# Two attentions of a four-layer network: row maxima taken 24 heads ahead, projections in halves, another order of loads

## The edit

The maxima of a batch are taken one per head, 24 heads ahead of that batch's scores: in turn b the heads 0 to 7 take batch b+1's heads 8 to 15, and the heads 8 to 15 take batch b+2's heads 0 to 7. The transposes of the maxima move from head 11 to head 8 and their split from head 11 to head 9. The projections k, q, v and y are each computed in two halves at two neighbouring heads, and all fills get other heads. In the masked attention the masks of batches 0 and 1 are loaded at the start, and later ones in another order. In the negative turns the statistics and the normalisation stand at the start of the turn. The ones of the key stacks are written by ScalarE, one slot at a time, instead of by one memset on VectorE.

```diff
 
 FILL_BANK = {"xnT": 1, "outs0": 0, "outs1": 1, "k": 0, "oT": 1, "q": 0, "y": 1, "v": 0, "maxima": 1, "bias": 1}
 AHEAD = {"xnT": 3, "outs0": -1, "outs1": -1, "k": 3, "oT": -1, "q": 3, "y": -1, "v": 1, "maxima": 1}
-FILLS_AT = {0: ("xnT",), 1: ("outs0", "outs1"), 2: ("k",), 3: ("oT",), 4: ("q",), 5: ("y",), 6: ("v",), 9: ("bias",),
-            11: ("maxima",)}
-
-MAXIMA_AT = {0: 1, 1: 1, 2: 1, 3: 1, 4: 1, 5: 1, 6: 2, 7: 2, 8: 2, 9: 2, 10: 2}
+FILLS_AT = {0: (("xnT", None),), 1: (("k", 0),), 2: (("k", 1),), 3: (("outs0", None), ("outs1", None)), 4: (("q", 0),),
+            5: (("q", 1),), 6: (("oT", None),), 8: (("maxima", None),), 9: (("v", 0), ("bias", None)), 10: (("v", 1),),
+            11: (("y", 0),), 12: (("y", 1),)}
+
+MAXIMA_LEAD = 24
 
 
 def has(b, ahead):
...
 
 def fills_at(b, h, biased):
 
-    for what in FILLS_AT.get(h, ()):
+    for what, half in FILLS_AT.get(h, ()):
         if what == "bias":
             if biased and b == -2:
-                yield what
+                yield what, half
         elif has(b, AHEAD[what]):
-            yield what
+            yield what, half
+
+
+def maximum_at(b, h):
+
+    u, head = divmod(b * H + h + MAXIMA_LEAD, H)
+    return (u, head) if 0 <= u < B else None
 
 
 def fill_numbers(biased):
...
     count, number = [0, 0], {}
     for b in range(FIRST_TURN, B + 1):
         for h in range(H):
-            for what in fills_at(b, h, biased):
-                count[FILL_BANK[what]] += 1
-                number[b, what] = count[FILL_BANK[what]]
+            for what, half in fills_at(b, h, biased):
+                if half != 1:
+                    count[FILL_BANK[what]] += 1
+                    number[b, what] = count[FILL_BANK[what]]
     return number
 
 
...
                 sp.dma_start(bq[:], w["bq"]).then_inc(qk_in, 16)
                 sp.dma_start(bk[:], w["bk"]).then_inc(qk_in, 16)
             load(1)
+            if masked:
+                for u in range(2):
+                    sp.dma_start(mask[:, u], rows(mask_drams[0], u)).then_inc(mask_in[u], 16)
+                    sp.dma_start(maskT[:, u], rows(mask_drams[1], u)).then_inc(maskT_in[u], 16)
             sp.dma_start(wv[:], w["wv"]).then_inc(vo_in, 16)
             sp.dma_start(wo[:], w["wo"]).then_inc(vo_in, 16)
             if biased:
...
                 sp.dma_start(bo[:], w["bo"].broadcast_to([P, D])).then_inc(vo_in, 16)
             load(2)
             for b in turns:
-                if b >= FIRST_TURN + 1 and has(b, 6):
-                    load(b + 6)
                 if has(b, 2):
                     if has(b, -1):
                         group_done.wait(sp, b - 1, NG)
                     make_stack(b + 2)
-                if masked and has(b, 2):
-                    if has(b, 0):
-                        maximum_ready.wait(sp, b, H)
-                    sp.dma_start(mask[:, b % 2], rows(mask_drams[0], b + 2)).then_inc(mask_in[b % 2], 16)
-                if masked and has(b, 1):
-                    if has(b, -1):
-                        mask_added.wait(sp, b - 1, H)
+                if b >= FIRST_TURN + 1 and has(b, 6):
+                    load(b + 6)
+                if masked and has(b, -1) and has(b, 1):
+                    mask_added.wait(sp, b - 1, H)
                     sp.dma_start(maskT[:, (b + 1) % 2], rows(mask_drams[1], b + 1)).then_inc(maskT_in[(b + 1) % 2], 16)
                 if has(b, -1) and x_dst is not None:
                     sum_ready.wait(sp, b - 1, 1)
...
                         stacked_all = STACK_DMAS * 16 * ((b + 2) // STACKS + 1)
                         sp.wait_ge(stacked[(b + 2) % STACKS], stacked_all)
                     send_parts(b + 3)
+                if masked and has(b, 1) and has(b, 3):
+                    maximum_ready.wait(sp, b + 1, H)
+                    sp.dma_start(mask[:, (b + 3) % 2], rows(mask_drams[0], b + 3)).then_inc(mask_in[(b + 3) % 2], 16)
                 if has(b, 1):
                     stack_maxima(b + 1)
             if x_dst is not None:
...
                 pool.tensor_tensor(part[:, 2], left[:], part[:, 1], ALU.subtract).then_inc(parts_ready[k].sem, 1)
 
             for b in turns:
-                if masked and has(b, 1):
-                    scale_maskT(b + 1)
-                if masked and has(b, 2):
+                if masked and has(b, 0) and has(b, 2):
                     scale_mask(b + 2)
+                if b < 0 and has(b, 4):
+                    deviation(b + 4)
                 if has(b, 3):
                     split(b + 3, "k")
                     split(b + 3, "q")
-                if has(b, 4):
+                if masked and b in (FIRST_TURN + 1, FIRST_TURN + 2):
+                    scale_mask(b + 3)
+                    scale_maskT(b + 3)
+                if masked and has(b, -1) and has(b, 1):
+                    scale_maskT(b + 1)
+                if b >= 0 and has(b, 4):
                     deviation(b + 4)
 
         @block.tensor
...
                         last = pe.transpose(dst[:, k, t * P:(t + 1) * P], src[:, t, k * P:(k + 1) * P], ident[:])
                 return last
 
-            def fill(b, what):
+            def fill(b, what, half):
 
                 bank = FILL_BANK[what]
-                if number[b, what] > 1:
+                if half != 1 and number[b, what] > 1:
                     pe.wait_ge(drained[bank], number[b, what] - 1)
                 out = work(what)
                 if what == "xnT":
...
                     else:
                         wait_drain(pe, b, "xnT")
                         weight, act = wq, xnT
-                    for g in range(KC):
-                        for k in range(KC):
-                            last = pe.matmul(out[:, g, :], weight[:, k, g * P:(g + 1) * P], act[:, k, :],
-                                             start=(k == 0), stop=(k == KC - 1))
+                    for k in range(KC):
+                        last = pe.matmul(out[:, half, :], weight[:, k, half * P:(half + 1) * P], act[:, k, :],
+                                         start=(k == 0), stop=(k == KC - 1))
                 if what == "v":
-                    for t in range(TB):
-                        for k in range(KC):
-                            last = pe.matmul(out[:, t, :], cT[:, b + 1, k, t * P:(t + 1) * P], wv[:, k, :],
-                                             start=(k == 0), stop=(k == KC - 1))
+                    for k in range(KC):
+                        last = pe.matmul(out[:, half, :], cT[:, b + 1, k, half * P:(half + 1) * P], wv[:, k, :],
+                                         start=(k == 0), stop=(k == KC - 1))
                 if what in ("outs0", "outs1"):
 
                     o_unloaded.wait(pe, b - 1, 1)
...
                     for k in range(KC):
                         last = pe.matmul(out[:, 0, :], bv_wide[:, k, :], wo[:, k, :],
                                          start=(k == 0), stop=(k == KC - 1))
-                last.then_inc(filled[bank], 1)
+                if half != 0:
+                    last.then_inc(filled[bank], 1)
 
             def raw_scores(u, h):
 
...
                 if b == FIRST_TURN + 2:
                     pe.wait_ge(vo_in, 16 * (4 if biased else 2))
                 if b == 0:
-                    pe.wait_ge(ones_set, 2)
-                done = 0
+                    pe.wait_ge(va_ones, 1)
                 for h in range(H):
                     if has(b, 0) and h < H - 1:
                         scores(b, h + 1)
-                    for what in fills_at(b, h, biased):
-                        fill(b, what)
-                    for _ in range(MAXIMA_AT.get(h, 0)):
-                        if has(b, 1):
-                            raw_scores(b + 1, done)
-                        done += 1
+                    for what, half in fills_at(b, h, biased):
+                        fill(b, what, half)
+                    if maximum_at(b, h):
+                        raw_scores(*maximum_at(b, h))
                     if has(b, 0) and h and h % HG == 0:
                         weigh(b, h // HG - 1)
                 if has(b, 1):
-                    if b == -1:
-                        pe.wait_ge(ones_set, 2)
                     scores(b + 1, 0)
                 if has(b, 0):
                     weigh(b, NG - 1)
...
                     m_out.wait(act, b, 16)
                     act.activation(m_parts[:, 0, :], m_full[:], ACT.Copy).then_inc(m_first.sem, 1)
 
+            def set_ones(slot):
+                act.activation(stack["k"][STACK:STACK_M, slot],
+                               consts["ones_row"][STACK:STACK_M].unsqueeze(1).broadcast_to([PARTS, H, S]),
+                               ACT.Copy).then_inc(stack_ones, 1)
+
             def exponent(b, h):
                 if masked:
                     mask_added.wait(act, b, h + 1)
...
                 act.wait_ge(qk_in, 64)
                 act.activation(bqs[:], bq[:], ACT.Copy, scale=score_scale).then_inc(bias_scaled, 1)
```

(40 more changed lines are left out.)

## The computation

```python
# x: (8, 256, 256), ctx: (8, 256, 256); 16 heads of 16; layer 0 has a mask and no biases, layer 2 biases and no mask
xn = layernorm(x)
q, k, v = heads(xn @ Wq + bq), heads(ctx @ Wk + bk), heads(ctx @ Wv + bv)
s = einsum("bhqd,bhkd->bhqk", q, k) * scale - 1e9 * mask
o = softmax(s) @ v
x = x + tanh(gate) * (merge(o) @ Wo + bo)
```

## The kernel as it stood

| | before |
|---|---|
| median of 3 runs | 2118.38 us |
| the profiled execution | 2124.38 us, span 2122.5 us |
| TensorE matmul busy | 1513.0 us (71%) |
| VectorE busy | 825.8 us (39%) |
| ScalarE busy | 604.3 us (28%) |
| GpSimd busy | 479.4 us (23%) |
| first and last masked add of layer 0 start at | 80.5 and 354.5 us |
| first and last exponent of layer 2 start at | 1211.7 and 1449.8 us |

### One profiled run, no edit

How to read it: one execution, slowest core, us unless ns; L and a number is a source line. 1 busy time by engine, 2 the same in 40 slices (tenths; PEclk the granted TensorE clock), 3 DMA queues, 4 the chain that set the end, 5 groups by cost and what they waited for, 6 DMA issues and landing times. The chain is left out here.

```text
span 2122.5 us, 27369 instructions
## 1 busy us (share of the span) xinstructions
PE 1513.0 (71%) x9756; PEld 1113.7 (52%) x9764; DVE 825.8 (39%) x2177; ACT 604.3 (28%) x1280; POOL 479.4 (23%) x612
## 2 busy tenths in 40 slices
PE   3678776255558799999994577776699647448773
PEld 2344343123335555799993345445598635437662
DVE  3667674788746331111113444443200154430002
ACT  1244333122266111111111244433233244112221
POOL 3313100000138200011111322101122127413331
PEclk7678776566669699999997799886799968569997
DMA  5544320100161320098872734301799543157775
GB/s 151 117 82 88 65 46 1 60 1 0 58 210 61 139 119 8 24 348 314 320 278 95 144 68 91 69 10 40 249 345 335 197 134 73 41 164 238 247 252 184
DMA packets 136475, 290.08 MB, mean 137 GB/s; under 512 B 15235, under 2 KB 93925, under 8 KB 121189
## 3 DMA queue, kind: packets, MB, share of 16 engines
q1 hardware_dynamic: 128276, 266.31, 41.2%
q0 software_dynamic: 8064, 22.03, 3.1%
HBM read 253.71 MB, written 34.57 MB: 136 GB/s over the span
## 5 line engine op out<-in xcount | busy, mean ns | idle before, releaser
L1937 PE MATMUL f_ps_a<-f_xT,f_wup 128*128 128x128 f32 x2064 | 257.6, 281 | 0.9 <-ACT f_xT L2007 0.9
L1937 PEld LDWEIGHTS f_ps_a<-f_xT,f_wup 128*128 128x128 f32 x2064 | 248.3, 198 | 2.4 <-ACT f_xT L2007 1.7
L1950 PE MATMUL f_ps_y<-f_wdown,f_hT 128*128 128x256 f32 x1032 | 238.2, 381 | 3.3 <-issue 3.3
L1950 PEld LDWEIGHTS f_ps_y<-f_wdown,f_hT 128*128 128x128 f32 x1032 | 191.0, 192 | 26.3 <-issue 3.7
L1838 POOL DMA_INDIRECT y_rows<-f_y,f_row x84 | 82.9, 987 | 482.3 <-ACT f_y L2033 239.9
L435 PE MATMUL a_ps_t<-a_q_stack,a_k_stack 99*128 99x256 bf16 x512 | 118.2, 323 | 88.0 <-DMA a_q_stack<-m_parts 52.1
L435 PEld LDWEIGHTS a_ps_t<-a_q_stack,a_k_stack 99*128 99x128 bf16 x512 | 41.4, 106 | 162.5 <-DVE a_masked_s L598 49.8
L424 PE MATMUL a_ps_n<-a_k_stack,a_q_stack 96*128 96x256 bf16 x512 | 105.8, 304 | 26.5 <-DVE a_maxima L584 14.5
L588 DVE TENSOR_REDUCE a_maxima<-a_ps_n 128x2 f32<-128x512 f32 x128 | 82.3, 688 | 106.6 <-PE a_ps_n L424 105.3
L531 ACT ACTIVATE a_probs<-a_masked_s 128x512 f32<-128x512 f32 x128 | 80.0, 629 | 152.4 <-DVE a_masked_s L598 151.8
L584 DVE CUSTOM_DVE_ANT_0 a_junk<-a_ps_n,a_mask 128x256 f32<-128x256 f32 x256 | 94.6, 420 | 60.1 <-PE a_ps_n L424 60.1
(11 more groups left out here) (290 smaller groups left out, 2670.8 us busy)
## 6 DMA issues: line engine op xcount, KB each, us to landing
f_wup<-in_f_experts SPq DMA_DIRECT2D x44, 1024.0 KB, 8.0
f_wdown<-in_f_experts SPq DMA_DIRECT2D x23, 1028.0 KB, 6.5
f_wdown<-in_f_experts SPq DMA_DIRECT2D x23, 1024.0 KB, 5.0
f_wup<-in_f_experts SPq DMA_DIRECT2D x46, 512.0 KB, 8.6
f_wup<-in_f_experts SPq DMA_DIRECT2D x78, 256.0 KB, 4.3
f_wdown<-in_f_experts SPq DMA_DIRECT2D x39, 512.0 KB, 4.6
a_q_stack<-q_parts SPq DMA_DIRECT2D x96, 128.0 KB, 7.0
m_lb<-m_rows SPq DMA_DIRECT2D x8, 1024.0 KB, 6.1
```

Of the source, the lines that this page charges most:

```text
L1937: last = pe.matmul(bank[:, q % 2, f * P:(f + 1) * P], wup[:, i % sets, half, col:col + P], xT[:, i % 2, k, :], start=(k == 0), stop=(k == ...
L1950: last = pe.matmul(ps_y[:, v % 2, 0:D], hT[:, i % 2, f * P:(f + 1) * P], wdown[:, i % sets, f * D:(f + 1) * D], start=(f == 0), stop=(f == ...
```

## Measured

The kernel now needs 3.8% less time.

With the change the program takes 2035.63 us (median of 4 runs, 2032.97 to 2039.27) against 2118.62 before (4 runs): ratio 0.9617, 95% interval 0.9592 to 0.9643, so 83.0 us less. The profiled execution after took 2032.97 us, with a span of 2031.1 us.

The account below looks back on a forecast made before the run. The prediction took both attentions to be bound by their order of work, not by one full engine. Turns (70 us) and masked start-up (about 12) gave 2118 - 82 = 2036 us, taken as 2040, range 2008 to 2078 us.

Parts of the forecast that it names:

- the hidden trip: Both attentions: the maxima's transposes, split and trip through DRAM run under heads 8 to 15 instead of holding TensorE.
- The wait at the turn's end: End of each turn: TensorE stood until the maxima had landed, 92.5 us in 30 waits, start-ups included.
- unmasked turns: Unmasked attention: about half of the idle time won back, 5 us for each of 7 turns.
- What hides the trip: A batch's maxima are complete by head 7 of the turn before, so their trip runs under heads 8 to 15.
- The masked turns: Masked attention: about half of the idle time won back, 5 us for each of 7 turns.
- Halves, and one maximum per head: Both attentions: whole projections become halves and maxima come one per head instead of two; no separate size given.
- The start-ups: Masked: memset off VectorE's path, masks no longer holding GpSimd, about 12 us; unmasked: ScalarE's copies take back VectorE's gain, 0.
- The other side: A stack landing after head 8 stops TensorE's queue; 3 us more than is won in each of 16 turns gives 2166 us.
- The sum: Whole program: 70 us from the turns and about 12 from the masked start-up, 2118 - 82 = 2036 us.

## Looking back

### Why the prediction was right

The main cause of the 83.0 us is the lead of 24 heads: put alone into the kernel before, it took the program from 2116.25 to 2059.15 us, 57.1 us less by the medians, 40 to 62 by the 95% interval. In the unmasked attention, where it gives 42.9 us, it works mainly by taking away TensorE's wait for the trip of the maxima through DRAM. In the masked one, where it gives 16.0, that wait is the smaller part, and what the rest comes from was not parted. The prediction's mechanism, the hidden trip, held as the main one in the unmasked attention and not in the masked one; that the total came within 1 us of its sum is luck.

**The wait at the turn's end.** The prediction said that TensorE stands at a turn's end until the maxima have come back, and that the new order hides this. That held, for the unmasked attention. (The 92.5 us that it read for this wait count matmuls and weight loads, whose waits overlap. The matmuls alone stood for 52.1 us: 25.5 in the seven unmasked turns, 9.6 in the seven masked ones, and 17.0 before the first scores of the two attentions.) With the wait alone taken away, by giving each batch the maxima of the one before, the program took 34.3 us less, and 36.9 us went from the unmasked turns; the lead alone took 42.9 us from them. With the lead in the kernel before and the trip started at head 13, 36.3 of the 42.9 were missing again. A turn gained more than it had waited: 5.1 us for a wait of 3.7, since the granted clock over the turn went from 0.91 to 1.00 and the same matmuls took 22.65 us instead of 25.07. Before that wait, from 1294 to 1300 us, the granted clock was 1.00; in the 2.41 us behind it, while TensorE was busy all the time, it was 0.50, the lower of the clock's two levels (1.2 and 2.4 GHz). The two matmuls of the batch's first scores took 0.61 us there, and 0.38 us in the changed kernel, where no wait stands before them.

The Trainium skill, "DMA: Bandwidth & Descriptors", section "Rules for kernel authors", advises to issue a transfer early, compute, and wait for it late, so that its fixed cost overlaps. This trace agrees, at the unmasked turn's end: before, the store took 1.55 us and the load 2.42 us from issue to the step that waited for them; after, the store still takes 1.53 us, and what changed is that TensorE's 3.80 us of standing still became none.

**What hides the trip.** The prediction put it down to the maxima being complete by head 7, so that the chain can start at head 8. That is only half of it: with the chain moved back to head 11 in the changed kernel, the time stayed at 2035.35 us and the waits that are shown were 0.46 to 0.60 us. What TensorE does in the meantime are the raw scores of the batch after the next, which the lead puts into heads 8 to 15, and there the y projection as well. With the chain at head 13, in the kernel before with the lead, the trip was laid bare: 79.5 us of waits in 16.

**The masked turns.** The prediction took 5 us for each of 7 masked turns, about half of what it read as idle time; the whole stretch gave 23.8 us. Six turns gave 18.5 us (218.2 before, 199.6 after), but 8.3 of it came in the last of the six and only 2.0 in each of the first five. The last one has less to do: the lead takes eight heads of raw scores and maxima ahead of the turns, into the start-up, and TensorE has 144 matmul records there instead of 159, VectorE 19.1 us of work instead of 24.4. (In the unmasked attention the last of six turns likewise gave 12 of 41 us.)

Taking away TensorE's wait gave only 3.8 us over this whole attention, while the lead with its trip laid bare kept 12.5 us of the 16.0 that it gave. So the wait is the smaller part. The rest came while several things changed together. VectorE's waits in those six turns, before (us, times, longest):

```profile
DVE a_junk L584 <- PE a_ps_n L424: 46.3, 32, 3.6
DVE a_masked_s L598 <- PE a_ps_t L435: 9.3, 10, 2.0
DVE a_m_rest L571 <- ACT a_m_parts L521: 8.4, 6, 1.4
```

and after:

```profile
DVE a_junk L605 <- PE a_ps_n L438: 46.1, 40, 3.2
DVE a_masked_s L619 <- PE a_ps_t L451: 1.8, 4, 0.6
...
DVE a_m_rest L592 <- ACT a_m_parts L532: 0.8, 1, 0.8
```

The masked add hardly waits for scores any more, nor the split of the maxima for ScalarE: 15.1 us less, and VectorE's busy time in the six turns falls by 5.3 us (151.7 to 146.4) with the work that was taken ahead. The split's wait doesn't set the turn by itself: with the chain moved back to head 11 in the changed kernel it was 5.6 us, and the six turns took 192.4 us. The wait for raw scores, the largest, is what it was, and there the idle time that this term of the sum counted on stayed.

The granted clock moved too. A masked turn in the kernel before, one without TensorE's wait, and one with the lead and its trip laid bare (length, then busy us of TensorE, its weight loads, VectorE, ScalarE, GpSimd; granted clock, DMA share, GB/s):

```profile
190.98:228.42 37.44, 29.26 (x179) 16.53 (x178) 26.16 (x94) 15.45 (x27) 9.67 (x10) 0.77 0.38 79
```

```profile
152.27:189.60 37.33, 29.09 (x179) 16.44 (x178) 25.97 (x94) 15.44 (x26) 9.67 (x10) 0.77 0.41 79
```

```profile
151.69:186.86 35.17, 24.39 (x179) 15.31 (x178) 25.84 (x94) 15.47 (x26) 9.67 (x10) 0.89 0.45 85
```

Before, TensorE was the fuller engine of these turns, not VectorE. In the changed kernel the same matmuls take it 25.3 to 27.1 us in the first four of the six turns, at clocks of 0.83 to 0.90. Whether the spread of the maxima shortens the turn and the clock follows, or the clock shortens it, no run parts.

**Halves, and one maximum per head.** The prediction counted both as gains. Projections put together again cost 11 us (2046.73 against 2035.63 us), 7.2 of it read in the masked turns. Maxima in pairs at every second head cost nothing: 2025.49 us, 10 less by the medians. So one maximum per head is not needed. Whether the maxima must reach into the last heads was not tried by itself: with the wait taken away and the maxima still in heads 0 to 10, the unmasked turns gained 36.9 of the lead's 42.9 us.

**The start-ups.** The prediction took 12 us for the masked one and 0 for the unmasked. They were 17.1 us gained and 3.2 lost. In the masked one ScalarE copies the first ones from 5.1 to 12.2 us, and TensorE's first transposes, held by their operands, start only at 10.84; in the unmasked one the same 7.12 us start at 1115.94 and the first drain, whose transposes are done at 1116.84, starts at 1123.08. The prediction named these copies as the cost there, and the first store of the key parts does come 17.2 us after the first weights' issue instead of 13.6. But the lead alone, with the memset still on VectorE and that store at 13.8, already made this start-up 2.0 us longer (61.6), so the 3.2 aren't the copies' alone. Of the masked start-up's 17.1 us, the lead alone gave 2.1, so some 15 belong to the memset, the masks, the early normalisation and the new places of the projections together; they weren't parted.

**The other side.** The prediction feared that a stack that is needed half a turn earlier would land too late and stop TensorE's queue. It did so in the two start-ups, 11.1 and 11.2 us, and in one later turn, 2.4 us. In the start-ups that is no new loss in full: the kernel before stood there for 11.1 and 5.9 us for the maxima, before the first scores. In the other turns the stack landed in time.

**The sum.** For masked turns, unmasked turns, masked and unmasked start-up 35 + 35 + 12 + 0 us was forecast, and 23.8 + 44.4 + 17.1 - 3.2 was found. The total, 82 against 82.1, is closer than its terms: masked turns too high by 11, unmasked ones too low by 9, start-ups too low by 2. The errors cancel, and the 5 us a turn were a share of the idle time and not the price of a wait; that is the luck in it.

### What to carry to other kernels

A round trip whose result is needed at a turn's end is hidden by independent work that stands behind its start, so look for work of a later turn to put there before you move the start itself. Ask of each stage by itself which engine ends the turn: the same lead gave 42.9 us in the attention where TensorE's wait stood at the turn's end, and 16.0, mostly by other ways, in the one where that wait was short. Count what a reordering moves out of a stretch before you call the stretch faster. A wait of TensorE can cost more than its length, since the matmuls behind it may run at the lower clock.

### What the runs showed of the hardware

Removing a wait of 3.7 us in a 33.3 us turn raised the granted clock of the turn from 0.91 to 1.00 and so gave 2.4 us of matmul time on top. Ones on 3 partitions cost about the same on either engine: 10.30 us for 12,288 columns by VectorE's memset, 3.61 us for 4,096 by ScalarE's copy (10.8 us for three). The wait at the turn's end did not lower the clock of every turn alike: a masked turn that stood for 5.32 us at its end had a granted clock of 0.89, a masked turn of the kernel before, with 1.06 us, had 0.77.
